# Attention: the first head's maxima go through three pairs of banks in turn in place of two

## The edit

The loop's steps go over three pairs of banks, `at_T`, two banks of `at_S`, and `at_UR`, in turn; the 13th step of a chunk takes the second pair. A step's matmuls wait for the reduction of three steps ago, and in the steps 1 and 12 of a chunk, whose pair was used two steps ago, for that of two steps ago. Nothing else is touched: the same matmuls and reductions, in the same order.

```diff
         FIRST = [Ts[:, :, :], Ss[:, 0:2, :], UR[:, :, :]]
+        FIRST_AT = [n % 3 for n in range(TAIL - 1)] + [1]
+        assert TAIL == 13
+
+        def first_ago(n):
+
+            return 2 if n in (1, TAIL - 1) else 3
...
                     dve.tensor_reduce(part[:, bass.ds(c, 1), 2 * n:2 * n + 2].rearrange("p a t -> p (a t)"),
-                                      FIRST[2 if n == TAIL - 1 else n % 2], AX.X, ALU.max).then_inc(top_part, 2)
+                                      FIRST[FIRST_AT[n]], AX.X, ALU.max).then_inc(top_part, 2)
...
-                    to = FIRST[2 if n == TAIL - 1 else n % 2]
-                    pe.wait_ge(top_part, c * T + (2 * n + TOPS))
+                    to = FIRST[FIRST_AT[n]]
+                    pe.wait_ge(top_part, c * T + (2 * (n - first_ago(n)) + TOPS + 4))
```

## The program it belongs to

```python
q = jnp.concatenate([q_c, _rope(q_r)], axis=-1)      # 8 heads, 64 + 32
k = jnp.concatenate([k_c, jnp.broadcast_to(_rope(k_r), ...)], axis=-1)
scale = 1.0 / jnp.sqrt(jnp.float32(UP_HEAD + ROPE_HEAD))
attn = jax.nn.softmax(jnp.einsum('bhqd,bhkd->bhqk', q, k) * scale, axis=-1)
o = jnp.einsum('bhqk,bhkd->bhqd', attn, v)...
x = o @ w_o + residual
```

## Baseline

| what | value |
|---|---|
| time, median of 3 | 4120.57 us (4117.59 to 4121.83) |
| the profiled execution's own time | 4112.19 us |
| its span | 4110.8 us |
| PE, DVE, ACT, POOL busy, share of the span | 90%, 63%, 41%, 29% |
| the loop of six chunks: first to last matmul's line start, first reduction's start, last reduction's end | 712.85 to 815.4, 714.20, 817.39 us |
| its reductions (128x1024), 78 | 1.224 us each, median |
| the 13 steps of the last 256 keys | 817.44 to about 828.4 us |
| the transposition, the first score's matmul | 829.03, 832.78 us |
| PEclk and PE busy from 712.80 to 817.50 us | 0.50, 93.51 us |

### Its profile

How to read it: one execution, slowest core, us unless ns; L and a number is a source line. 1 busy time by engine, 2 the same in 40 slices (tenths; PEclk the granted TensorE clock), 3 DMA queues, 4 the chain that set the end, 5 groups by cost and what they waited for, 6 DMA issues and landing times. The chain is left out here.

```text
span 4110.8 us, 67285 instructions
## 1 busy us (share of the span) xinstructions
PE 3709.7 (90%) x20044; PEld 2770.3 (67%) x20044; DVE 2600.4 (63%) x4677; ACT 1702.0 (41%) x2747; POOL 1185.0 (29%) x1044
## 2 busy tenths in 40 slices
PE   5999886899999999999999999999399999899580
PEld 4888752366666666666666666665299998799570
DVE  5888665867677676776767767644444444466464
ACT  3777542034334443433444443444333333344350
POOL 0000000033333433333433333444023332333115
PEclk9999898599999999999999999999599999899795
DMA  3333249110100101001010010000221211654473
GB/s 110 118 118 121 88 156 290 40 42 6 43 6 4 44 6 44 6 4 44 6 44 5 6 43 6 5 1 0 62 70 64 69 64 39 226 193 160 145 214 110
DMA packets 168629, 289.75 MB, mean 70 GB/s; under 512 B 47747, under 2 KB 144373, under 8 KB 159490
## 3 DMA queue, kind: packets, MB, share of 16 engines
q1 hardware_dynamic: 156348, 253.58, 19.9%
q0 software_dynamic: 12112, 34.08, 2.5%
HBM read 214.88 MB, written 72.97 MB: 70 GB/s over the span
## 5 line engine op out<-in xcount | busy, mean ns | idle before, releaser
L1350 ACT ACTIVATE at_P<-at_S 128x512 f32<-128x512 f32 x1352 | 808.9, 598 | 920.0 <-PE at_S L1397 805.3
L1223 DVE TENSOR_REDUCE at_part<-at_T 128x512 f32 (+1 forms) x1092 | 745.5, 690 | 407.5 <-PE at_T L1374 406.0
L1208 POOL TENSOR_TENSOR at_even<-at_even,at_P 128x512 f32<-128x512 f32 x568 | 735.2, 1294 | 806.1 <-ACT at_P L1350 799.7
L1412 PE MATMUL at_UR<-at_P,at_V 128*64 128x512 f32 x2496 | 598.9, 596 | 0.0
L1397 PE MATMUL at_S<-at_Qhi,at_Khi 98*128 (+1 forms) x1248 | 523.8, 420 | 1.4 <-ACT at_P L1350 1.4
L1397 PE MATMUL at_S<-at_Qlo,at_Khi 98*128 (+1 forms) x1248 | 488.9, 392 | 0.0
L1397 PE MATMUL at_S<-at_Qhi,at_Klo 98*128 (+1 forms) x1248 | 488.1, 391 | 0.0
L1374 PE MATMUL at_T<-at_Khi,at_Qhi 98*128 (+1 forms) x1092 | 425.3, 400 | 0.0
L1412 PEld LDWEIGHTS at_UR<-at_P,at_V 128*64 128x64 f32 x2496 | 182.6, 137 | 357.4 <-issue 331.8
L1236 DVE TENSOR_TENSOR at_odd<-at_odd,at_P 128x512 f32<-128x512 f32 x560 | 403.9, 721 | 26.4 <-ACT at_P L1350 6.3
L1397 PEld LDWEIGHTS at_S<-at_Qhi,at_Khi 98*128 98x128 f32 x1248 | 234.5, 188 | 124.8 <-issue 87.1
(11 more groups left out here) (310 smaller groups left out, 6999.6 us busy)
## 6 DMA issues: line engine op xcount, KB each, us to landing
ga_adj<-in_adj_dram SPq DMA_DIRECT2D x26, 1664.0 KB, 6.8
cr_adj<-in_adjT_dram SPq DMA_DIRECT2D x26, 1664.0 KB, 7.3
ed_rows<-combine SPq DMA_DIRECT2D x52, 512.0 KB, 3.7
es_w<-in_L_ffn_W_dram SPq DMA_DIRECT2D x64, 256.0 KB
qc<-lu_hilo SPq DMA_DIRECT2D x32, 416.0 KB, 4.6
kc<-lu_hilo SPq DMA_DIRECT2D x32, 416.0 KB, 4.5
slots_in<-cr_zero POOLq DMA_DIRECT2D x11, 768.0 KB
es_x<-slots_in SPq DMA_DIRECT2D x32, 264.0 KB
```

Source lines behind the costliest of these rows:

```text
L1208: pool.tensor_tensor(even[:, :], even[:, :], Pr[slot_p(kind, j)][:, :], ALU.add).then_inc(even_sum, 1)
L1223: dve.tensor_reduce(part[:, at, n:n + 1].rearrange("p a t -> p (a t)"), Tp[slot][:, :], AX.X, ALU.max).then_inc(top_part, 1)
L1350: act.activation(Pr[slot_p(kind, j)][:, :], Sp[slot_s(kind, j)][:, :], ACT.Exp, scale=SCALE).then_inc(expd, 1)
L1412: done = pe.matmul(Up[half * UP:(half + 1) * UP, :], V[b][:, j, :], Pr[slot_p(kind, j)][:, :], start=(j < 2), stop=(j >= T - 2))
```

## On the chip

The edit hardly moved the run time (-0.27%).

| what | before | after |
|---|---|---|
| time, median of 18 runs each, in one comparison | 4114.68 us (4109.44 to 4121.83) | 4101.74 us (4098.18 to 4115.40) |
| ratio after to before | | 0.9973, 95% interval 0.9965 to 0.9981 |
| the profiled execution's own time | 4112.19 us | 4102.25 us |
| its span | 4110.8 us | 4100.8 us |
| the loop: first reduction's start to last one's end | 714.20 to 817.39: 103.2 us | 713.40 to 805.96: 92.6 us |

The kernel became faster by 12.9 us, with an interval of 7.8 to 14.4 us (0.0019 and 0.0035 of 4114.68). Each figure of the kernel before is a sample: the three runs that stood ahead of the prediction had a median of 4120.57 us, the eighteen beside the changed kernel, these three among them, one of 4114.68. In the two traces the loop became 10.6 us shorter, and what follows up to the first scores took the same 15.4 us.

What follows compares the result with a forecast made beforehand. The prediction took the first head's maxima loop to be bound by TensorE and VectorE at once, 1.22 us each. Gains of 7.7 (wait), 1.7 (last keys) and 1.0 (first scores) summed to 10.4 us: 4110.2 us, range 4104 to 4117.

Steps and rivals of the forecast that it cites:

- the loop's loss ends the kernel later one for one: Loop of the first head's maxima: it stands alone, so time lost there ends the kernel equally later.
- the chain of waits is the loss, and the third pair takes it away: Same loop: with two bank pairs each engine waits 0.20 us per two steps; the change removes that and adds no work.
- both engines need 1.22 us per step at the half clock: Same loop: a pair of matmuls and the reduction of a pair each take 1.22 us at the half clock.
- the term for the removed wait: Same loop: 78 reductions of 1.224 us are 95.5 us against 103.2, a gain of 7.7 us.
- TensorE would run 12 steps without a gap and the clock rise: Loop's start: 12 gapless TensorE steps, 14.6 us, should raise the clock; fills then take about half as long.
- The ground for it: First scores, kernel before: a gapless run from 832.78 us had the full clock after some 5 us.
- the 11 waits for two steps ago cost nothing: Steps 1 and 12 of the loop's chunks: their remaining waits cost nothing, because the clock should rise.
- The 0.28 us that the prediction gave for the half clock: Steps 1 and 12: at the half clock each of 11 waits gives back some 0.28 us, about 3 us in all.
- The 2.7 us for the last keys and the first scores: After the loop, if the clock lasts: 1.7 us from the last 256 keys, 1.0 counted for the first scores.
- the sum of 10.4 us: Whole kernel: total gain of 7.7 + 1.7 + 1.0 us, giving 4110.2 us.
- a clock that stays at half: Whole kernel: if the clock does not rise, the time is nearer 4116 us.

## Looking back

### Why the direction was right and the path to it wrong

The main cause of the 12.9 us (7.8 to 14.4): before, each pair of banks was filled, reduced and filled again in a chain of 2.65 us, and with two pairs taken in turn this chain gave two steps, so a step took 1.32 us. With a third pair the chain has the time of three steps (3.4 us at 1.13 each), which is more than it needs, and VectorE's own pace, one reduction every 1.13 us, is left. The loop of 78 steps fell from 103.2 to 92.6 us. With the third pair but the old wait for two steps ago the kernel took 4117.15 us beside 4116.14 of the kernel before: no gain at all.

- **That the loop's loss ends the kernel later one for one** held as far as the spread of the runs lets it be seen. From the loop's end to the first scores both kernels took 15.4 us, the loop gained 10.6 us, and the profiled spans differ by 10.0. That two single spans agree so well is partly luck: with the third pair but the old wait the loop took 103.1 us, as before, and that profile's span was 4120.3 us beside 4110.8. The medians carry it better: with every wait for two steps ago gone the loop was 14.9 us shorter and the time 16.4 us (11.1 to 19.8).
- **That the chain of waits is the loss, and the third pair takes it away** held.
- **That both engines need 1.22 us per step at the half clock** failed, and this is the first step that went wrong. 1.22 us is the listed length of a reduction and of two matmuls, from first start to last end; it is not the distance at which they can follow one another. Left alone, reductions started every 1.13 us, and pairs of matmuls every 0.85 us. So the term for the removed wait was mis-sized: said to be 7.7 us, it measured 14.9 with every wait for two steps ago gone as well (103.2 less 88.3). The Trainium skill, "TensorE: Matmul & The Clock Gate", section "Back-to-back issue gap", gives N/1.2 ns for N columns at the half clock; an estimate from it is 427 ns for 512 columns and 0.853 us for a pair. The trace agrees with 0.85. The Trainium skill, "TensorE: Matmul & The Clock Gate", section "Single matmul latency", gives (219 + N)/1.2 ns for one bf16 matmul over 128 rows; an estimate from it is 609 ns for 512 columns. The trace's rows (98 rows, not bf16) list 628 ns for a matmul right behind another and 797 for the first one after a wait.
- **That TensorE would run 12 steps without a gap and the clock rise** failed, as a consequence. At 0.85 us against 1.13 TensorE is ahead after three fills, and from then on it waits for a reduction in nearly every step (0.63 us at its weight load). The granted clock was 0.50 throughout. The ground for it held where it could be tried: with reductions over half the keys TensorE did run without a gap, and the clock was full some 6 us after the first matmul.
- **That the 11 waits for two steps ago cost nothing** (steps 1 and 12 of a chunk, whose pair was used two steps ago) failed with it. At the half clock each cost 0.38 us, which is the chain of 2.64 us less two reductions at 1.13; the loop without them took 88.3 us, 4.3 less. The 0.28 us that the prediction gave for the half clock was too little as well; its own pace of 1.22 us would have left 0.20.
- **The 2.7 us for the last keys and the first scores** did not come: 15.4 us before and after. Even with the clock at full in the loop (reductions over half the keys) it fell back to half within the last 256 keys, and the scores started at half.

Both paces could be read in the trace of the kernel before, at the half clock. The loop's second reduction, whose banks were full by 714.91, starts 1.14 us after the first; and in the first scores matmuls of 256 columns start 0.21 us apart though each is listed with 0.41, so four times 0.21, or 0.85 us, is an estimate for a pair of 512 columns:

```profile
713.86 1.05 PE L1497 MATMUL at_S<-at_Khi,at_Qhi 98*128 x2
...
714.20 1.23 DVE L1316 TENSOR_REDUCE at_part<-at_T 128x1024 f32 x1 [17.59 <-PE at_T L1497]
...
715.34 1.22 DVE L1316 TENSOR_REDUCE at_part<-at_S 128x1024 f32 x1
...
833.14 0.41 PE L1394 MATMUL at_S<-at_Qhi,at_Klo 98*128 98x256 f32 x1
...
833.35 0.41 PE L1394 MATMUL at_S<-at_Qlo,at_Khi 98*128 98x256 f32 x1
```

So the sum of 10.4 us lay close to the measured 12.9, and to the loop's 10.6, by luck, as its errors cancel: 7.2 us too little for the wait, 4.3 too little charged for the two-step waits, 2.7 for a clock that never rose. What the prediction said for a clock that stays at half, which is what came, was nearer 4116 us: a gain of some 4.6 us, less than half of the loop's 10.6.

The time itself, 4101.74 us, lies 2.3 us under the forecast range of 4104 to 4117. Of the 8.5 us between it and the forecast 4110.2, 5.9 are the starting point (a median of three runs, 4120.57, where eighteen gave 4114.68), 2.5 the difference between 12.9 and 10.4. Taken from 4114.68 the same sum gives 4104.3. The range was too narrow for a base of three runs that the profiled execution of the same kernel, at 4112.19, already put in doubt.

### What to carry to other kernels

For a ring of buffers between two engines write down three numbers: the pace of each engine (start to start where it waits for nothing) and the full chain of one buffer (fill, hand-over, drain, hand-over) divided by the number of buffers; the largest of them is the time of a step. By this rule a step takes 1.32 us with two pairs (2.65 over 2), 1.13 with three (VectorE's pace) and 1.06 with two pairs and reductions over half the keys (2.12 over 2); the loops measured 103.2, 88.3 (with no break in the ring) and 82.1 us for 78 steps, which is 1.32, 1.13 and 1.05. Read the paces from rows whose data had come earlier, never from the listed lengths, which overlap from one row to the next. A missing bracket alone does not show that: in the kernel before, the reduction at 739.25 carries none and starts 1.22 us after the last one (738.03), but only because the matmuls that it reads had just ended (737.88 and 1.22 us, so 739.10):

```profile
737.88 1.22 PE L1497 MATMUL at_T<-at_Khi,at_Qhi 98*128 x2
```

Where the order of the buffers breaks, so that one is wanted again two steps after its last use, the chain shows once more: here 0.38 us, 11 times in six chunks.

### What the runs showed of the hardware

- A reduction of 128x1024 from PSUM is listed with 1.21 to 1.22 us and followed by the next after 1.13; at 128x512 it is 0.68 listed, 0.60 from start to start. In the kernel with halved reductions:

```profile
725.45 0.68 DVE L1322 TENSOR_REDUCE at_part<-at_UR 128x512 f32 x1
...
726.05 0.68 DVE L1322 TENSOR_REDUCE at_part<-at_T 128x512 f32 x1
```

- TensorE can be listed as busy for 86.47 of 88 us and still be granted only half its clock, while its weight loads wait for VectorE in nearly every step; with reductions over half the keys the clock was full after a gapless start of some 6 us, and later waits of about 0.3 us per step did not take it away for 45 us (720 to 765). Each is read from one profile. Whether the changed loop with whole reductions would also hold a full clock, once it had it, was not tried.
